# Head mixing on quarter corners of the matrix array, channels ordered by even and odd heads, implied waits left out and task lists reordered

**Profile.** One profiled execution on the slowest core, in us unless ns is written; L12 is line 12 of the kernel. 1 busy time (PEld: TensorE's weight loads), 2 busy tenths in 40 slices (PEclk: granted clock), 3 DMA queues, 4 the chain that ended last, 5 costly groups with the idle time before them and its releaser, 6 DMA issues. The chain is left out here.

```text
span 196.1 us, 4653 instructions
## 1 busy us (share of the span) xinstructions
PE 164.9 (84%) x1294; PEld 139.3 (71%) x1294; DVE 162.8 (83%) x770; ACT 117.6 (60%) x258; POOL 121.7 (62%) x272
## 2 busy tenths in 40 slices
PE   0679677998999999999999999999999957847312
PEld 0559467877887979797979797979798756646211
DVE  1567778697999999999999999999999989855621
ACT  0331444468677686868686868686868557464420
POOL 3010556885696868686878787878777786650220
PEclk9999999999999999999999999999999999988975
DMA  5800132011034243364324242415040409303312
GB/s 161 210 0 19 36 84 80 28 57 55 2 29 108 31 131 57 107 31 134 80 87 98 65 108 57 119 44 131 6 113 2 107 0 112 80 0 80 76 44 67
DMA packets 36777, 13.91 MB, mean 71 GB/s; under 512 B 19088, under 2 KB 36624, under 8 KB 36752
## 3 DMA queue, kind: packets, MB, share of 16 engines
q1 hardware_dynamic: 36752, 13.62, 30.3%
HBM read 7.32 MB, written 2.10 MB: 48 GB/s over the span
## 5 line engine op out<-in xcount | busy, mean ns | idle before, releaser
L725 ACT ACTIVATE y<-bank,conv_bias,taps 128x256 f32<-128x256 f32 x48 | 25.4, 563 | 17.2 <-PE bank L901 10.9
L760 ACT ACTIVATE hr<-bank,round_s,scale_s 128x512 f32<-128x512 f32 x32 | 23.0, 773 | 3.0 <-DVE scale_s L652 3.0
L419 POOL TENSOR_SCALAR hq<-hr 128x1024 bf16<-128x1024 f32 x16 | 16.7, 1047 | 11.7 <-ACT hr L760 11.7
L886 PE MATMUL bank<-xqT,w1T 128*128 128x256 f32 x96 | 23.9, 385 | 0.0
L643 DVE TENSOR_REDUCE am<-bank 128x2 f32<-128x1024 f32 x16 | 19.5, 1219 | 4.7 <-PE bank L913 4.7
L901 PE MATMUL bank<-xqT,w1T_tap 128*128 128x256 f32 x96 | 23.3, 378 | 0.0
L839 PE MATMUL bank<-qk,tab 64*128 64x256 f32 x128 | 19.1, 419 | 4.0 <-ACT qk L694 4.0
L616 DVE SCALAR_TENSOR_TENSOR y<-bank,taps,y 128x252 f32<-128x252 f32 x48 | 21.0, 465 | 1.4 <-ACT y L725 1.1
L924 PE MATMUL bank<-w2T,hqT 128*128 128x128 bf16 x128 | 10.4, 227 | 12.4 <-issue 8.3
L901 PEld LDWEIGHTS bank<-xqT,w1T_tap 128*128 128x128 f32 x96 | 18.1, 189 | 2.6
L623 DVE SCALAR_TENSOR_TENSOR y<-bank,taps,y 128x252 f32<-128x252 f32 x48 | 19.8, 467 | 0.0
(11 more groups left out here) (94 smaller groups left out, 419.7 us busy)
## 6 DMA issues: line engine op xcount, KB each, us to landing
x_in<-in_x SPq DMA_DIRECT2D x16, 128.0 KB, 2.5
ctx_in<-in_ctx SPq DMA_DIRECT2D x16, 128.0 KB, 2.6
x_res<-in_x SPq DMA_DIRECT2D x16, 128.0 KB, 2.6
result<-res SPq DMA_DIRECT2D x16, 128.0 KB, 2.2
w_in<-in_L_ffn_w SPq DMA_DIRECT2D x2, 256.0 KB, 3.6
hqT<-hq SPq DMA_TRANSPOSE x16, 2.8
tab<-in_table SPq DMA_DIRECT2D x1, 232.0 KB, 3.3
wq_s<-in_L_xattn_wq SPq DMA_DIRECT2D x1, 64.0 KB, 3.2
```

Of the source, the lines that this page charges most:

```text
L725: last = sc.activation(y[:, c.slot, j], hid_tile(j), ACT.Identity, bias=conv_bias[:, j:j + 1], scale=taps[:, j, 1:2])
L760: last = sc.activation(hr[:, c.slot, t], bank67[:, t], ACT.Identity, bias=round_s[:, 0:1], scale=scale2_s[:, c.slot, t:t + 1])
L886: last = mm(hid_tile(j), w1T[:, j], xqT[:, c.slot, :, 1:L + 1], start=True, stop=True)
```

**Timings so far.**

| | before |
|---|---|
| median of 3 runs | 198.54 us (198.37 to 200.18) |
| the profiled execution's own time | 197.93 us |
| its span | 196.1 us |
| PE busy | 164.9 us (84%) |
| PE weight loads busy | 139.3 us (71%) |
| DVE busy | 162.8 us (83%) |
| ACT busy | 117.6 us (60%) |
| POOL busy | 121.7 us (62%) |
| mean granted TensorE clock | 0.972 of full speed |

**Computes.**

```python
def xattn(queries, keys, values, wq, wk, wv, wo):       # queries = layernorm(x), keys = values = ctx
    Q, K, V = (split into H = 16 heads, [B, H, Dh = 8, L = 64]) of queries @ wq, keys @ wk, values @ wv
    corr = irfft(rfft(Q) * conj(rfft(K)), n=L)          # along the positions
    top_vals, top_idx = top_k(corr, 4)
    w = softmax(top_vals)
    for i in range(4):                                  # rolls V along the 8 channels of a head
        gather_idx = (arange(Dh) - top_idx[..., i]) % Dh
        out = out + w[..., i, None] * take_along_axis(V, gather_idx[..., None], axis=2)
    return out.reshape(B, L, 128) @ wo

def ffn(x, w1, conv_w, conv_b, w2):
    h = bit_linear(x, w1)                               # activations to 8 bits per row, weights to -1, 0, 1
    h = silu(depthwise_conv1d(h, conv_w, conv_b))       # three taps along the positions, 512 channels
    return bit_linear(h, w2)

x = x + xattn(layernorm(x), ctx, ctx, ...)
x = x + ffn(layernorm(x), ...)
```

**Patch.** The channels of Q, K and V are put in the order (side, pair, channel of the head), the side being 0 for even and 1 for odd heads, by reading `wq_mid` and `wk_s` through a view and by a copy `wv_side` of the value weights. The matrix of a sequence is then zero between the two sides, and `mixT` holds only the 64 columns that a side needs. The product of a side takes 64 rows of the array and 64 columns, the two sides on opposite corners. Waits that others imply are left out. The lists of all engines are reordered, and many tasks move by one step (the task lists get a lag of up to 9).

```diff
-QUADS = 128 // 32
+QUADS = 64 // 32
-LAST_LAG = 8
+LAST_LAG = 9
-        mixT = sb("mixT", [128, 2, NB, 128])
+        mixT = sb("mixT", [128, 2, NB, 64])
+        def by_side(w):
+            return w.rearrange("k (h s d) -> k s h d", s=2, d=DH)
+            pool.tensor_copy(wv_side[:, :].rearrange("k (s h d) -> k s h d", s=2, d=DH), by_side(wv_s)).then_inc(s_wv_side, 1)
 # q_and_k (PE)
-                        last = mm(bank01[:, 1, at:at + 128], xcT[:, c.slot, n, t * 128:(t + 1) * 128], w[:, :], start=True, stop=True)
+                        last = mm(bank01[:, 1, at:at + 128], xcT[:, c.slot, n, t * 128:(t + 1) * 128], by_side(w), start=True, stop=True)
 # mixed (PE)
-                if c.has(1):
-                    pe.wait_ge(s_x2, c.number)
                 for b in range(NB):
-                    at = slice(b * L, (b + 1) * L)
-                    by_side = mixT[:, c.slot, b].rearrange("p (h s d) -> p s d h", s=2, d=DH)
                     for side in range(2):
-                        last = mm(bank3[side * L:(side + 1) * L, at], vT[:, c.slot, at], by_side[:, side], start=True, stop=True)
+                        of = (b + 2 * side) % NB
+                        rows = slice(side * L, (side + 1) * L)
+                        last = mm(bank3[rows, of * L:(of + 1) * L], vT[rows, c.slot, of * L:(of + 1) * L],
+                                  mixT[rows, c.slot, of].rearrange("p (h d) -> p d h", d=DH), start=True, stop=True)
 # two of the many waits left out
             def largest(c):
                 dve.wait_ge(s_corr, c.number + 1)
-                if c.has(2):
-                    dve.wait_ge(s_drop, c.number - 1)
             def lags(c):
-                dve.wait_ge(s_top_v, c.number + 1)
-                if c.has(2):
-                    dve.wait_ge(s_shift, c.number - 1)
 # SP
-                for task, lag in ((load_x, 0), (load_res, 4), (turn_hq, 7), (load_ctx, 0), (store, 8)):
+                for task, lag in ((load_x, 0), (turn_hq, 7), (store, 9), (load_res, 3), (load_ctx, 0)):
 # POOL
-                for task, lag in ((hit_pairs, 3), (round_x, 5), (roll_sum, 3), (quant_x, 5), (near_heads, 3),
-                                  (quant_h, 7), (spread, 3), (variances, 0), (roots, 0), (norm2, 4), (prob, 2),
-                                  (hit, 2)):
+                for task, lag in ((quant_x, 5), (quant_h, 7), (variances, 0), (roots, 0), (norm2, 4), (prob, 2),
+                                  (hit, 2), (hit_pairs, 2), (roll_sum, 2), (near_heads, 2), (round_x, 4), (spread, 2)):
 # DVE
-                for task, lag in ((drop, 3), (moments1, 1), (lags, 3), (below, 3), (peak2, 7), (inv_below, 3),
-                                  (shift, 3), (grow, 3), (unit2, 7), (same, 3), (total, 3), (scale2, 7),
-                                  (inv_total, 3), (conv_left_4, 6), (peak1, 5), (conv_left_5, 6), (unit1, 5),
-                                  (scale1, 5), (conv_right_5, 6), (conv_right_4, 6), (spectrum, 2), (stats1, 0),
-                                  (finish, 8), (residual, 4), (turn_near, 3), (stats2, 4), (largest, 2), (moments2, 4)):
+                for task, lag in ((scale1, 6), (residual, 5), (conv_right_5, 7), (turn_near, 4), (conv_right_4, 7),
+                                  (stats2, 5), (moments1, 1), (finish, 9), (largest, 3), (moments2, 5), (drop, 3),
+                                  (lags, 3), (below, 3), (peak2, 7), (inv_below, 3), (shift, 3), (grow, 3),
+                                  (unit2, 7), (same, 3), (total, 3), (scale2, 7), (inv_total, 3), (spectrum, 2),
+                                  (peak1, 5), (stats1, 0), (conv_left_4, 6), (unit1, 5), (conv_left_5, 6)):
 # ACT
-                for task, lag in ((silu_product, 5), (v, 1), (silu, 5), (xc, 0), (xq_T, 4), (tanh_drop, 1), (q_k, 0),
-                                  (middle_tap_4, 4), (middle_tap_5, 4), (round_h, 5), (q_spectrum, 0), (mixed, 2)):
+                for task, lag in ((q_spectrum, 1), (middle_tap_4, 5), (middle_tap_5, 5), (v, 1), (round_h, 6),
+                                  (xc, 0), (silu_product, 5), (silu, 5), (q_k, 0), (xq_T, 4), (tanh_drop, 1),
+                                  (mixed, 2)):
 # PE
-                for task, lag in ((xc_T, 0), (corr, 1), (xq_T, 4), (h_T, 5), (q_and_k, 0), (hidden_4, 4),
-                                  (hidden_5, 4), (hidden_conv, 4), (dft, 0), (mixed, 2), (values, 0), (output, 6),
-                                  (project, 2)):
+                for task, lag in ((dft, 1), (hidden_4, 5), (hidden_conv, 5), (hidden_5, 5), (values, 1), (project, 3),
+                                  (xc_T, 0), (corr, 1), (output, 7), (q_and_k, 0), (mixed, 2), (xq_T, 4), (h_T, 5)):
```

More of the change, by code:

```diff
@@ L90, in tables @@
     t[:, T_NEAR:T_NEAR + NEAR] = c[:, None] // DH % NEAR == np.arange(NEAR)[None, :]
-    t[:, T_BLOCK:T_BLOCK + QUADS] = c[:, None] // 32 == np.arange(QUADS)[None, :]
+    t[:, T_BLOCK:T_BLOCK + QUADS] = c[:, None] // 32 % QUADS == np.arange(QUADS)[None, :]
     t[:, T_ROLL:T_ROLL + DH] = (c[:, None] % DH - np.arange(DH)[None, :]) % DH
@@ L175, in build @@
         neg_half = sb("neg_half", [128, 2 * NT])
-        wq_mid = sb("wq_mid", [128, 128])
+        wq_mid, wv_side = sb("wq_mid", [128, 128]), sb("wv_side", [128, 128])
         x_in, ctx_in = sb("x_in", [128, 2, NT, D]), sb("ctx_in", [128, 2, NT, D])
@@ L233, in build @@
             sem(n) for n in ("s_wr", "s_wc", "s_wq", "s_wtap", "s_w1T_ps", "s_w2T_ps", "s_wtapT_ps", "s_weights"))
-        (s_st1, s_mv1, s_var, s_rstd, s_wq_mean, s_wq_mid, s_xcT_ps, s_xcT, s_qk_ps, s_v_ps, s_qk, s_v, s_dft,
+        (s_st1, s_mv1, s_var, s_rstd, s_wq_mean, s_wq_mid, s_wv_side, s_xcT_ps, s_xcT, s_qk_ps, s_v_ps, s_qk, s_v, s_dft,
          s_q_spec, s_spec, s_corr, s_top_v, s_top_i, s_shift, s_drop, s_same, s_tanh) = (sem(n) for n in (
-             "s_st1", "s_mv1", "s_var", "s_rstd", "s_wq_mean", "s_wq_mid", "s_xcT_ps", "s_xcT", "s_qk_ps", "s_v_ps",
+             "s_st1", "s_mv1", "s_var", "s_rstd", "s_wq_mean", "s_wq_mid", "s_wv_side", "s_xcT_ps", "s_xcT", "s_qk_ps", "s_v_ps",
              "s_qk", "s_v", "s_dft", "s_q_spec", "s_spec", "s_corr", "s_top_v", "s_top_i", "s_shift",
@@ L323, in _ @@
             pool.wait_ge(s_const, CONSTS)
+            pool.wait_ge(s_wqkvo, 64)
+            pool.tensor_copy(wv_side[:, :].rearrange("k (s h d) -> k s h d", s=2, d=DH), by_side(wv_s)).then_inc(s_wv_side, 1)
             def variances(r):
@@ L338, in roots @@
                 pool.wait_ge(s_var, r.number + 1)
-                if r.first and r.number >= 2:
-                    pool.wait_ge(s_qk, r.number - 1)
                 pool.tensor_tensor(rstd[:, r.slot, cols], var[:, r.slot, cols], neg_half[:, cols], ALU.pow).then_inc(s_rstd, 1)
@@ L344, in norm2 @@
                 pool.wait_ge(s_rstd, c.number + BEHIND + 1)
-                pool.wait_ge(s_neg_m2, c.number + 1)
-                if c.has(2):
-                    pool.wait_ge(s_xr, c.number - 1)
                 for t in range(NT):
@@ L380, in near_heads @@
                 pool.wait_ge(s_roll, c.number + 1)
-                if c.has(2):
-                    pool.wait_ge(s_nearT, c.number - 1)
                 pool.tensor_tensor(near_s[:, c.slot].rearrange("p b (h d) -> p b h d", d=DH),
@@ L390, in spread @@
                 pool.wait_ge(s_nearT, c.number + 1)
-                if c.has(2):
-                    pool.wait_ge(s_mixed_ps, c.number - 1)
                 pool.tensor_tensor(mixT[:, c.slot].rearrange("p b (q n) -> p b q n", n=32),
@@ L407, in quant_x @@
                 pool.wait_ge(s_xr, c.number + 1)
-                if c.has(2):
-                    pool.wait_ge(s_xqT_ps, c.number - 1)
                 for t in range(NT):
@@ L445, in weight_quant @@
                 dve.wait_ge(s_conv, 32)
-                dve.wait_ge(s_table, 16)
                 vec.tensor_scalar(taps[:, :, :], taps_in[:, :, :], w_base[:, 0:1], None, ALU.mult).then_inc(s_weights, 1)
@@ L476, in stats, with moments @@
                 last.then_inc(s_st, 1)
[L478 to L481, removed]
+            def moments(c, st, norm, s_mv):
                 for t in range(NT):
@@ L487, in stats1 @@
                 dve.wait_ge(x_loaded[c.slot], 16 * c.turn + 16)
-                if c.has(2):
-                    dve.wait_ge(s_mv1, c.number - 1)
                 stats(c, x_in[:, c.slot], st1, s_st1)
             def moments1(c):
-                moments(c, st1, s_st1, 0, s_mv1, s_var)
+                dve.wait_ge(s_st1, c.number + 1)
+                moments(c, st1, 0, s_mv1)
             def spectrum(c):
@@ L516, in drop @@
                 dve.wait_ge(s_top_v, c.number + 1)
-                if c.has(2):
-                    dve.wait_ge(s_tanh, c.number - 1)
                 vec.tensor_tensor(drop_s[:, c.slot].rearrange("p (b i) -> p b i", b=NB), top_v[:, c.slot, :, 0:TOP],
@@ L522, in shift @@
             def shift(c):
-                dve.wait_ge(s_top_i, c.number + 1)
-                if c.has(2):
```

(69 more changed lines are left out.)

5 lines of the change are left out of this document (removed).

**Predicted.** The prediction took PE and DVE, both full in the middle stretch, to bound the kernel: some 14 steps times DVE's smaller saving of 0.25 us give 3.5 us, so 198.5 - 3.5 = 195.0 us, range 190.5 to 200.0.

**Effect.** New time over old: 1.0577, so slower.

The changed kernel takes 210.43 us (median of 4 runs, 208.93 to 212.1) against 198.49 us before (median of 4 runs). The run of 212.1 us was a slow one, at a granted clock of 0.949, and the ratio is that of the other runs: 1.0577, 95% interval 1.0511 to 1.0643. The change makes the kernel slower by nearly 6%.

The account below looks back on a forecast made before the run.

Parts of the forecast that it names:

- Two engines are full, so the period falls by the smaller of their savings: Middle of the run, PE and DVE full: the 9.52 us step falls only if both shorten, by the smaller saving, 0.25 us.
- The mixing falls from 1.02 to about 0.6 us on opposite corners: Mixing products on PE: the two sides share neither rows nor columns, so they run side by side, saving 0.4 us a step.
- VectorE saves 0.25 us a step: DVE: fewer waits, other work between dependent small operations, same arithmetic; estimated saving 0.25 us a step, the smaller one.
- The way to the other side: DVE waits behind PE's projection and correlation 0.25 us a step more than it saves: about 202 us; slower by over 1%, 0.17.
- Fill and drain unchanged: Start and end of the run: taken as unchanged, so only the some 14 full steps save time.
- The spreading on GpSimd lies in a chain that has slack: Spreading on POOL: halving it only shortens a chain with slack; no saving counted for it.

**Why the prediction was wrong.**

The prediction was 195.0 us and faster; measured were 210.43 us against 198.49, a ratio of 1.0577 (1.0511 to 1.0643). The main cause is the order of the new task lists, which closes two loops of waits; the larger one runs through the load of x. With that load issued ahead of SP's other transfers the ratio falls to 1.0302, and with the statistics of x later in VectorE's list to 1.0286: 5 to 6 us of the loss, about half, taken back by either cut.

- *Two engines are full, so the period falls by the smaller of their savings.* This is the step that failed. It takes the period to be the largest sum of work, and holds only while every operand is there on time. The rule says what a step cannot be shorter than, not what it will be. A new list changes the distance between producers and consumers, and the prediction priced this only for two waits of VectorE. Its list of engines left out SP, which is never busy by the profile but works its issues in order. Before, x landed 2.8 us ahead of its use. The change takes the statistics of x ahead of the convolution's taps and puts one more load between the transpose and the load of x. The circle (statistics, turned weights, spread, quantizations, transpose, store, two loads, load of x) came to 10.4 to 11.8 us, longer than the 9.52 us of a step before, and VectorE stood 1.0 to 2.4 us in each step waiting for x.
- *The mixing falls from 1.02 to about 0.6 us on opposite corners.* Missed: 1.07 us. The evidence cited was the transform, whose products on half of the rows do run side by side: 132 ns for 256 streamed columns, where a product on all rows takes 217 ns. But each of those streams 256 columns, and the mixing only 64 per load of 64 columns; besides, the mixing already ran on two halves of the array before, on those of the columns. That this is why the corners save nothing was not tested. Put into the kernel before, alone, the corners cost 0.9% (0.5 to 1.4%).
- *VectorE saves 0.25 us a step.* Partly met. The unit of the first quantization fell from 0.19 to 0.07 us as argued; over the whole kernel VectorE is busy 1.5 us less, about 0.1 us a step. It could not pay, since no step of the new kernel is limited by VectorE's sum.
- *The way to the other side: the new lists make VectorE wait for its residual addition and its search for the largest values by more than it saves, about 202 us.* Its direction was right, that new lists cost more in waits than they save; but the wait was another, that for the load of x, and its price was too low.
- *Fill and drain unchanged.* The fill became 4.0 us shorter and the drain 5.1 us longer. That the two nearly cancel is luck.
- *The spreading on GpSimd lies in a chain that has slack.* The slack was spent: the spreading is one of the tasks of the circle above (0.61 us of it).

The second loop is a little smaller: of the 10.0 us that ten steps lost, cutting the circle took back 4.4, and about 3.5 more went with this loop. With x out of the way a step took 10.07 us, still 0.55 more than before. The new lists run the transform ahead of the hidden products, where before the transform, the mixing and the values' products, 2.6 us of work, lay between these and output. Now 2.2 us of TensorE's work are left to cover ScalarE's last taps, copy of the values and rounding, behind which the output product waits, with one more copy ahead of the products for q and k. With the load of x early and ScalarE rounding only half of the hidden activations, all other lists as they were, the step fell to 9.71 us and the ratio to 1.0126, so 0.36 us are this loop's. Of the remaining 0.19 us, 0.05 are the mixing; 0.14 go with products on a part of the array having more neighbours that use all of it. That these are TensorE's own products is shown: with the rounding halved TensorE was idle for 0.2 us in ten steps, and the same products took 97.0 us instead of 95.0. By the rows, the products at such borders take 0.05 to 0.10 us longer (0.54 instead of 0.44 for the keys, 0.97 instead of 0.88 for the transposes of h, 0.27 instead of 0.22 for those of xq). The new order has four such borders in a step, the old one two, since transform and mixing stood side by side. The longer time goes with the place and not with the product: when output was put between the keys and the mixing, output took 0.54 us instead of 0.45 and the keys 0.45 again. No run took the borders away without meeting another wait, so the sum of these 0.14 us is read from rows and not from a time. The Trainium skill, "TensorEngine Tiling (Array Packing)", section "Key Properties", says that a change of the tiling mode drains the engine; the trace agrees, with 0.05 to 0.10 us a border. What the waits left out brought alone was not measured.

**What to carry to other kernels.**

Before a list is reordered, write down for each operand how long it lies ready before its use, transfers and their issuing queue among them: the new order may spend each of these slacks, and an engine without busy time can close a loop. When several engines are nearly full, their lists fit only each other: moving output behind the products for q and k, to take away one wait of 0.3 us, uncovered another one and cost 2%. A matrix product on a smaller part of the array need not save time: here 64 rows took as long as 128. Look at the time of one instruction and at how many columns it loads and streams.

**What the runs showed of the hardware.**

Sixteen fp32 instructions of 64 rows, 64 columns and 64 streamed columns, alternating between two opposite corners, took 1.07 us, and those of 128 rows on the two halves of the columns 1.02 us. Products on the whole array next to products on a part of it took 0.05 to 0.10 us longer than among themselves. The issue of one transpose held SP's list for 1.24 us, plain transfers of 128 KB for 0.4 to 0.6 us, so that four transfers put the fifth back by 3.0 us, more than it took to land (2.3 us).
